# First cross attention: fewer small loads and another order of its first part; quantised network: row passes moved to GpSimd

## Chip, core and metric

The kernel runs on one core of one Trainium2 chip. The metric is the device time of the one launch in microseconds: the median of three runs stands for a kernel. PE is the matrix engine (TensorE; PEld its weight loads), DVE the vector engine, ACT the scalar engine, POOL GpSimd, SP the engine that issues the loads.

## What is computed

Two decoder layers on x (8 sequences of 256 tokens, 256 features), each an attention, a cross attention to a context of 1601 tokens of 128 features, and a feed-forward part, all with a layer norm in front and a residual sum behind. Two of the six parts matter here.

The first cross attention has 16 heads of 16 features. Queries and keys are normed per head; the last 16 context tokens are attended to apart, with weights of their own:

```
q  = ln(x @ Wq + bq, qn_w, qn_b)             # per head of 16
k  = ln(y_main @ Wk + bk, kn_w, kn_b);  v = y_main @ Wv + bv
k2, v2 = ln(y_dca @ Wkv_dca ..., kn_dca_w, kn_dca_b), ...
out = (softmax(q k' / 4) v + softmax(q k2' / 4) v2) @ Wo + bo
```

The quantised network (layer 1, in the place of its attention) takes 2048 rows:

```
xq = round(rms(x, g1) * 127 / max|.|);  y = xq @ ternary(w_gate)
h  = silu(y[:704]) * y[704:]
hq = round(rms(h, g2) * 127 / max|.|);  z = hq @ ternary(w_down)
```

## The kernel before

All stages run one after the other; each is a block in which every engine has a program of its own, written out by hand, and engines wait for each other by semaphores (`sem` lists them, `wait_ge` waits for a count). Within an engine the order of the text is the order of execution. `Chain.link` makes an engine wait for its own instruction before the next one. x stays on the chip from stage to stage (`keep_x`).

**`cross_attention_0`** (prefix `xa`). The heads are done in four groups (`NGR`) for each of the 8 sequences, so there are 32 rounds. A round projects the context to keys and values in four chunks (`project`, `take_keys` on DVE, `take_values` on ACT), sums the squares (`squares` on ACT, `sum_keys` on DVE), norms the keys (`weigh` and `norm_keys` on POOL: product with w13, power -1/2, two more passes), splits them into three bfloat16 parts (`split_first`, `split_second` on DVE, `first_third` on ACT, `third` on POOL), transposes them (`key_columns`: PE, drained by ACT), and takes the maxima of the scores in eight fills (`fill` on PE, `maximum` on DVE). In the steady loop these steps stand among the score and value products of the rounds before. Ahead of that loop stands the first part, which the change is about: all loads, constants, first norm of x, queries, and the keys of the first three groups.

The order of the first part before: SP issues 41 weight loads (`rows` broadcasts a vector to all partitions; L644), then the context of sequence 0 (`keys(0)`, L648). The key norm's weights w13 and b13 hold 13 slots of 16 numbers; each slot is loaded by itself (L661 to 664). DVE waits for all loads and for POOL's masks (L755, 756), then zeroes `va` (L757), centres the weights by head (L766 to 768), scales w13 and qnw, makes `qst` with its two mask columns (L774 to 777), sets `centred`; PE transposes the masks and the value bias, DVE copies the masks into two rows of every key tile (`kf`, L783 to 786), PE multiplies the bias by Wo, and DVE adds it to bo (L790). Only then DVE norms the first x (`rows(0)`, `row_norm(0)`, L796 to 804; the root is POOL's `row_root`). PE goes on with x columns, `queries` (L1122), `project_all(0)`, `query_columns`, `project_all(1)`, key columns of group 0, `project_all(2)`, key columns of group 1, and the eight fills of the first round, one set after the other.

**`bit_mlp`** (prefix `bit`). After the weights are made ternary and the moments of all rows of x are taken, 16 tiles of 128 rows go through `step(n, a)`, two buffers deep; a step also prepares the rows of tile n + 2. DVE does nearly everything between the products: `rows` (centre x and multiply by g1, L1943; maximum, L1945; scales; three passes of `quantise`, L1936 to 1938), h (L1961), product with g2 (L1965), maximum, `add` of the tile before, and `quantise` of h. POOL does one power a tile (L1889).

Of the kernel before, what the change touches and what calls it, by code (L numbers as in the profile page):

```python
# [16 lines left out]
P = 128  # L17
# [512 lines left out]
def cross_attention_0(nc, k, ctxT, wqd, bqd, wkvd, bkvd, wdcad, bdcad, qnwd, qnbd, knwd, knbd, dwd, dbd, wod, bod):  # L530
# [61 lines left out]
    with Scope(nc, "xa") as s:  # L592
# [16 lines left out]
        kv, kr, eps = s.sb("kv", [P, KT * G]), s.sb("kr", [P, KT * G]), s.sb("eps", [P, KT * G])  # L609
        hm = s.sb("hm", [P, 32])  # L610
# [12 lines left out]
        (weights, prepared, ctx_landed, masks, centred, ve_ready, rstd_ready, xn_ready, q_summed, q_ready, qst_ready, const_psum, consts,  # L623
# [4 lines left out]
            "qst_ready", "const_psum", "consts", "j_filled", "k_taken", "v_taken", "squared", "summed", "kw_ready", "z_ready", "rest_ready", "k1_ready",  # L628
# [10 lines left out]
        with nc.Block() as block:  # L639

            @block.sync
            def _(sp):
# [31 lines left out]
            LOADS = 11 + 2 * (KT - 1) + 6  # L674

            @block.gpsimd
            def _(pool):
# [75 lines left out]
            def _(dve):  # L753
                chain = Chain(dve, dve_chain)
                dve.wait_ge(weights, 16 * LOADS)  # L755
                dve.wait_ge(masks, 2)
                chain.link(nc.vector.memset(va[:, :, :, :, :], 0.0))  # L757
                chain.link(nc.vector.memset(va[:, :, :, :, HD:HD + 1], 1.0))
                for slot, mask in ((KT - 1, live_main), (KT, live_dca)):
                    z = va[:, :, slot, :, HD:HD + 1].rearrange("p g h o -> p g (h o)")  # L760
                    chain.link(nc.vector.tensor_scalar(z, z, mask[:, 0:1], None, ALU.mult))
                chain.link(nc.vector.tensor_tensor(bv[:, 0, :], bv[:, 0, :], bv[:, 1, :], ALU.add))
                for w in (wq[:, :, :].rearrange("p c (h d) -> p (c h) d", d=HD), bq[:, :].rearrange("p (h d) -> p h d", d=HD),
                          *(z[:, :].rearrange("p (h m d) -> p h m d", m=2, d=HD)[:, :, 0, :] for z in (wkv, wdca, bkv, btail))):
                    n = w.shape[1]
# [18 lines left out]
                for t in range(1, KT - 1):  # L784
                    nc.vector.tensor_copy(kf[:, :, t * P:t * P + P], kf[:, :, 0:P])
# [2207 lines left out]
```

## Time and profile before

| | us |
|---|---|
| median of 3 runs (4665.45 to 4672.73) | 4671.29 |
| the profiled execution | 4663.75 |
| its span, first to last instruction | 4662.0 |
| first part of the first cross attention, from its loads to its steady loop | 215 to 386 |
| quantised network, from its first rows | 1980 to 2147 |

Times in the rows below are from the start of that span. In a timeline a row is: start, duration, engine, line and operation, output and inputs, shape, count; in brackets how long the engine had been idle and what ended that. A window's row gives busy time and, in brackets, the number of instructions. In the views of a tile or a line, durations are ns, smallest, median and largest, and then the first and the last start.

### The profile page before, as it was taken

To read this page: it belongs to the slowest core of one execution; us is meant where nothing else is said; L and a number is where in the kernel's file an instruction comes from. 1 tells how busy PE (TensorE), PEld (TensorE's weight loads), DVE (VectorE), ACT (ScalarE), POOL (GpSimd) and SP (SyncE) were. 2 spreads that over 40 slices of the span, in tenths; PEclk is the share of its full clock that TensorE was granted. 3 is DMA by queue.
4 is the path that set the end of the run, shared out by engine and by line. 5 is a ranking of instruction groups with operands and counts; after the bars stand their busy time and mean duration, and the time that the engine had idled before them with its cause. 6 is when DMAs were issued, how large, how long until landed. Compare 5 with 4: busy or idle time off the path is not lost. (4 is left out here: it accounts for less than half of the span.)

```text
span 4662.0 us, 77368 instructions
## 1 busy us (share of the span) xinstructions
PE 4070.9 (87%) x26947; PEld 2890.5 (62%) x26947; DVE 2951.8 (63%) x5391; ACT 2625.2 (56%) x5477; POOL 1082.1 (23%) x692
## 2 busy tenths in 40 slices
PE   7738999999985699546999999999999999999798
PEld 4424555555543496213787787787777777788644
DVE  4346777777754424776666666666676666666575
ACT  4416777777874424423666666666666666666200
POOL 0035565655613402501000012111121111200000
PEclk9858999999997899766999999999999999999799
DMA  0000000000004288200000000000000000000000
GB/s 24 19 11 8 9 9 9 9 9 2 9 1 153 97 271 269 70 0 15 1 8 8 1 15 1 15 1 8 9 1 15 1 15 1 1 1 1 8 0 18
DMA packets 92256, 130.97 MB, mean 28 GB/s; under 512 B 15016, under 2 KB 80848, under 8 KB 90576
## 3 DMA queue, kind: packets, MB, share of 16 engines
q1 hardware_dynamic: 82704, 101.31, 6.8%
q0 software_dynamic: 9216, 25.18, 1.6%
q8 instruction: 211, 3.46, 0.3%
q14 instruction: 125, 1.02, 0.1%
HBM read 93.42 MB, written 33.03 MB: 27 GB/s over the span
## 5 line engine op out<-in xcount | busy, mean ns | idle before, releaser
L2550 PE MATMUL xb_pS<-xb_qe,xbw_eT 128*128 128x256 f32 x3328 | 845.4, 384 | 35.0 <-ACT xb_qe L2404 29.5
L2618 PEld LDWEIGHTS xb_pV<-xb_eK,xb_sc 128*128 128x128 f32 x6656 | 777.2, 192 | 56.9 <-issue 31.1
L2618 PE MATMUL xb_pV<-xb_eK,xb_sc 128*128 128x129 f32 x6656 | 783.2, 276 | 8.2 <-ACT xb_sc L2475 4.5
L2425 ACT ACTIVATE xb_sc<-xb_pS,xbw_rk 128x256 f32<-128x256 f32 x1536 | 637.9, 471 | 217.9 <-PE xb_pS L2550 200.5
L2550 PEld LDWEIGHTS xb_pS<-xb_qe,xbw_eT 128*128 128x128 f32 x3328 | 589.6, 192 | 143.1 <-issue 39.5
L2371 DVE TENSOR_TENSOR xb_sc<-xb_sc,xb_pM 128x1664 f32<-128x1664 f32 x256 | 471.7, 1884 | 126.4 <-PE xb_pM L2639 125.4
L1065 ACT ACTIVATE xa_probs<-xa_pS 128x512 f32<-128x512 f32 x832 | 453.4, 598 | 72.1 <-PE xa_pS L1196 54.6
L2475 ACT ACTIVATE xb_sc<-xb_sc 128x1664 f32<-128x1664 f32 x256 | 407.4, 1591 | 30.2 <-DVE xb_sc L2371 30.2
L877 DVE TENSOR_REDUCE xa_mpart<-xa_pA 128x1 f32<-128x1024 f32 x256 | 313.2, 1223 | 113.8 <-PE xa_pA L1169 111.5
L2313 DVE TENSOR_TENSOR xb_most<-xb_most,xb_sc 128x768 f32<-128x768 f32 x256 | 244.6, 956 | 209.3 <-ACT xb_sc L2425 206.9
L1207 PE MATMUL xa_pY<-xa_probs,xa_va 128*32 128x256 f32 x3584 | 280.5, 391 | 0.4 <-ACT xa_probs L1065 0.4
L705 POOL TENSOR_TENSOR xa_kr<-xa_kv,keep_minus_half 128x52 f32<-128x52 f32 x32 | 277.3, 8665 | 2.5
L1196 PE MATMUL xa_pS<-xa_qTs,xa_kT 98*128 98x256 bf16 x1664 | 262.9, 274 | 15.4 <-ACT xa_probs L1065 14.9
L2427 ACT ACTIVATE xb_sc<-xb_pS,xb_dead,xbw_rk 128x256 f32<-128x256 f32 x128 | 72.2, 564 | 360.8 <-PE xb_pS L2550 360.8
L2300 DVE TENSOR_REDUCE xb_kss<-xb_sq 128x4 f32<-128x512 f32 x260 | 177.8, 684 | 144.5 <-ACT xb_sq L2410 137.8
L2534 PE MATMUL xb_pS<-xbw_wk,xbw_eT 128*128 128x512 f32 x520 | 265.7, 593 | 0.0
L994 ACT ACTIVATE xa_kT<-xa_pT 96x1024 bf16<-96x1024 bf16 (+1 forms) x224 | 215.4, 962 | 34.5 <-PE xa_pT L1159 29.0
L2245 POOL TENSOR_TENSOR xb_kss<-xb_kss,xb_eps 128x16 f32<-128x16 f32 x65 | 14.2, 218 | 946.1 <-DVE xb_kss L2300 946.1
L1196 PEld LDWEIGHTS xa_pS<-xa_qTs,xa_kT 98*128 98x128 bf16 x1664 | 142.0, 97 | 132.2 <-ACT xa_probs L1065 59.3
L2410 ACT ACTIVATE xb_sq<-xb_pS 128x512 f32<-128x512 f32 x324 | 193.0, 596 | 54.6 <-PE xb_pS L2534 47.5
L2246 POOL TENSOR_TENSOR xbw_rk<-xb_kss,keep_minus_half 128x16 f32<-128x16 f32 x65 | 188.8, 2905 | 5.1
L2253 POOL TENSOR_TENSOR xb_qss<-xb_qss,xb_eps 128x8 f32<-128x8 f32 x32 | 6.6, 205 | 754.7 <-DVE xb_qss L2295 754.7
(482 smaller groups left out, 7047.0 us busy)
## 6 DMA issues: line engine op xcount, KB each, us to landing
exp_wa<-in_moe_w13T SPq DMA_DIRECT2D x64, 352.0 KB, 4.5
expert_in<-route_zeros SPq DMA_DIRECT2D x4, 2048.0 KB, 20.0
exp_xs<-expert_in SPq DMA_DIRECT2D x64, 128.0 KB, 3.5
expert_out<-exp_yo SPq DMA_DIRECT2D x64, 128.0 KB, 3.7
xbw_eT<-in_ctxT SPq DMA_DIRECT2D x8, 800.5 KB, 4.4
xa_eT<-in_ctxT SPq DMA_DIRECT2D x8, 792.5 KB, 4.1
xb_eK<-in_ctx_rows SPq DMA_DIRECT2D x8, 768.0 KB
exp_wb<-in_moe_w2T SPq DMA_DIRECT2D x64, 88.0 KB
```

The lines of the kernel that those rows point to most:

```text
L705: chain.link(nc.gpsimd.tensor_tensor(kr[:, :], kv[:, :], k.minus_half[:, 0:KT * G], ALU.pow))
L877: nc.vector.tensor_reduce(mpart[:, t, i, 0:1], pA[:, :, :].rearrange("p a n -> p (a n)"), AX.X, ALU.max).then_inc(a_free, 1)
L1065: nc.scalar.activation(probs[:, (g * KT + kt) % 2 * 2 + half, :], pS[:, half, :], ACT.Exp, scale=SCALE).then_inc(probs_ready, 1)
L1196: last = pe.matmul(pS[:, half, a * S:(a + 1) * S], kT[:, g, 2 * half + a, kt * P:kt * P + P], qTs[:, g % 2, 2 * half + a, :], start=True, ...
L1207: last = pe.matmul(pY[PAD * i:PAD * i + PAD, lo:lo + S], va[:, g, slot, i, :], pr, start=slot in (0, KT), stop=slot >= KT - 1, tile_positi ...
L2313: chain.link(nc.vector.tensor_tensor(most[:, :, :], most[:, :, :], sc[:, par, 3 + 3 * part:6 + 3 * part, :], ALU.max))
L2371: nc.vector.tensor_tensor(z, z, pM[:, 1, t * P:(t + 1) * P].unsqueeze(1).to_broadcast([P, KT, P]), ALU.subtract).then_inc(sub_ready, 1)
L2425: ins = nc.scalar.activation(dst, src, ACT.Copy, scale=r)
L2475: nc.scalar.activation(z, z, ACT.Exp).then_inc(probs_ready, 1)
L2534: pe.matmul(pS[:, at_, :], eT[:, par, t * P:t * P + P], wk[:, g * C:(g + 1) * C], start=True, stop=True).then_inc(filled, 1)
L2550: last = pe.matmul(pS[:, at_, (kt % 2) * S:(kt % 2) * S + S], eT[:, epar, kt * P:kt * P + P], qe[:, par, :], start=True, stop=True)
L2618: last = pe.matmul(pV[:, t, 0:HD + 1], sc[:, sp_, kt, t * P:(t + 1) * P], eK[:, par, kt, 0:HD + 1], start=kt == 0, stop=kt == KT - 1)
```

## The change

In `cross_attention_0`:

```diff
-                for t in range(KT - 1):
-                    rows(w13[:, t, :], knwd)
-                    rows(b13[:, t, :], knbd)
+                rows(w13[:, 0, :], knwd)
+                rows(b13[:, 0, :], knbd)
...
-            LOADS = 11 + 2 * (KT - 1) + 6
+            LOADS = 11 + 2 + 6
```

POOL takes the first root ahead of its wait for `centred`, and no longer weighs and norms group 0:

```diff
+                row_root(0)
                 pool.wait_ge(centred, 1)
-                row_root(0)
                 norm_queries(0)
-                for m in range(3):
+                third(0)
+                for m in (1, 2):
                     weigh(m)
```

DVE no longer waits for the loads first. Its constants are taken apart, and it norms the keys of group 0 itself (the old block L755 to 791 is gone from its place):

```diff
+                chain.link(nc.vector.memset(qst[:, :, :, :], 0.0))
+                ...
+                nc.vector.tensor_scalar(qst[:, 0, 1, ROWS + 1:KR], live_dca[:, 0:1], 1.0, None, ALU.mult).then_inc(marked, 1)
                 rows(0)
                 row_norm(0)
+                chain.link(nc.vector.memset(va[:, :, :, :, :], 0.0))
+                ...
+                dve.sem_inc(prepared, 1)
+                kf = kT[ROWS:KR, :, :, :].rearrange("p g h n -> p (g h) n")
+                dve.wait_ge(const_psum, 1)
+                ...
+                dve.sem_inc(consts, 1)
+                dve.wait_ge(weights, 16 * LOADS)
+                ...
+                dve.sem_inc(centred, 1)
+                chain.link(nc.vector.tensor_tensor(bv[:, 0, :], bv[:, 0, :], bv[:, 1, :], ALU.add))
+                for z in (w13, b13):
+                    for lo, hi in ((1, 2), (2, 4), (4, 8), (8, KT - 1)):
+                        chain.link(nc.vector.tensor_copy(z[:, lo:hi, :], z[:, 0:hi - lo, :]))
+                    chain.link(nc.vector.tensor_scalar(z[:, KT - 1, :], z[:, KT - 1, :], live[:, 0:1], None, ALU.mult))
+                chain.link(nc.vector.tensor_scalar(w13[:, :, :], w13[:, :, :], root, None, ALU.mult))
+                ...
+                nc.vector.tensor_copy(y[:, 0, :, :], bvs).then_inc(consts, 1)
                 take_queries(2)
...
                 sum_keys(0)
+                dve.wait_ge(summed, 1)
+                chain.link(nc.vector.tensor_tensor(kv[:, :], kv[:, :], eps[:, :], ALU.add))
+                rsqrt(nc, chain, kr[:, :], kv[:, :], room[:, :])
+                chain.link(nc.vector.tensor_tensor(kw[:, :, :, :], kk[:, :, :, :], w13[:, :, :].unsqueeze(2).to_broadcast([P, KT, G, HD]), ALU.mult))
+                dve.sem_inc(kw_ready, 1)
+                ...
+                split_first(0, 1)
+                split_second(0)
                 split_queries(0, 0, 8)
...
                 sum_keys(1)
+                dve.wait_ge(const_psum, 2)
+                chain.link(nc.vector.tensor_copy(yT[:, :, 0:P], pA[:, 0, 0:DC * P].rearrange("p (c n) -> p c n", c=DC)))
+                dve.sem_inc(consts, 1)
+                dve.wait_ge(const_psum, 3)
+                nc.vector.tensor_tensor(bo[:, :], bo[:, :], pA[:, 1, 0:D], ALU.add).then_inc(consts, 1)
                 split_first(1, 6 + 7)
```

ACT waits for `prepared` 2 in place of loads and `centred`. PE transposes the masks as soon as they are `marked`, waits for `consts` 1, then does x columns; the loads and `centred` are waited for ahead of the queries, and the bias product and the key columns of group 1 move:

```diff
                 x_columns(0, 1)
+                pe.wait_ge(weights, 16 * LOADS)
+                pe.wait_ge(centred, 1)
                 queries(2)
...
                 project_all(1)
+                pe.wait_ge(consts, 2)
+                ...
+                last.then_inc(const_psum, 1)
+                pe.wait_ge(consts, 3)
+                for c in range(DC):
+                    last = pe.matmul(pA[:, 1, 0:D], yT[:, c, 0:P], wo[:, c, :], start=c == 0, stop=c == DC - 1)
+                last.then_inc(const_psum, 1)
                 for i in range(7):
                     key_columns(0, 0, i, 6 + i + 1)
                 project_all(2)
-                for i in range(7):
-                    key_columns(1, 1, i, 13 + i + 1)
-                pe.wait_ge(consts, 2)
+                pe.wait_ge(consts, 4)
                 for f in range(FILLS):
+                    if f < 7:
+                        key_columns(1, 1, f, 13 + f + 1)
                     fill(0, 0, f, 0)
                     fill(0, 0, f, 1)
```

In `bit_mlp`, xg, am, inv and hg get a second buffer, and POOL the row passes:

```diff
+                def weigh(n, a):
+                    chain.link(nc.gpsimd.tensor_tensor(xg[:, a, :], k.x[:, n, :], mv[:, n, 0:1].to_broadcast([P, D]), ALU.subtract))
+                    nc.gpsimd.tensor_tensor(xg[:, a, :], xg[:, a, :], g1[:, :], ALU.mult).then_inc(xg_ready, 1)
+
+                def quantise_rows(n, a):
+                    pool.wait_ge(scale_ready, n + 1)
+                    if not first(n, 2):
+                        pool.wait_ge(xqT_psum, n - 1)
+                    z = xg[:, a, :]
+                    chain.link(nc.gpsimd.tensor_tensor(z, z, inv[:, a:a + 1].to_broadcast([P, D]), ALU.mult))
+                    chain.link(nc.gpsimd.tensor_scalar(z, z, MAGIC, MAGIC, ALU.add, ALU.subtract))
+                    nc.gpsimd.tensor_scalar(xq[:, a, :], z, 127.0, -128.0, ALU.min, ALU.max).then_inc(xq_ready, 1)
...
                 def step(n, a):
+                    chain.restart()
+                    if not final(n, 2):
+                        weigh(n + 2, a)
+                    pool.wait_ge(h_ready, n + 1)
+                    if not first(n, 2):
+                        pool.wait_ge(hq_ready, n - 1)
+                    nc.gpsimd.tensor_tensor(hg[:, a, :], h[:, a, :], g2[:, :], ALU.mult).then_inc(hg_ready, 1)
                     pool.wait_ge(ms2_ready, n + 1)
                     nc.gpsimd.tensor_tensor(rs2[:, a:a + 1], ms2[:, a:a + 1], k.minus_half[:, 0:1], ALU.pow).then_inc(rs2_ready, 1)
+                    if not final(n, 2):
+                        quantise_rows(n + 2, a)
```

On DVE `rows` keeps the maximum and the scales, behind a wait for `xg_ready`, and comes right after h; the maximum of hg waits for `hg_ready`, and the three passes over h stay:

```diff
-                    chain.link(nc.vector.tensor_tensor(hg[:, :], h[:, a, :], g2[:, :], ALU.mult))
+                    if not final(n, 2):
+                        dve.wait_ge(h_ready, n + 1)
+                        rows(n + 2, a)
                     dve.wait_ge(ss_ready, n + 1)
                     ...
+                    dve.wait_ge(hg_ready, n + 1)
...
-                    if not final(n, 2):
-                        rows(n + 2, a)
```

## Rows read from the trace of the kernel before

**Rows 1.** Windows of the two stages: us, busy time by engine, granted clock, DMA
```profile
215.00:386.00 171.00, 60.15 (x289) 41.07 (x290) 67.20 (x121) 24.50 (x37) 59.67 (x31) 0.51 0.08 20
...
1980.00:2147.00 167.00, 82.66 (x320) 33.83 (x320) 130.93 (x337) 45.86 (x96) 8.81 (x16) 0.60 0.00 0
```

**Rows 2.** Timeline of the cross attention's start: POOL, SP, DVE
```profile
217.71 0.19 POOL L689 TENSOR_TENSOR xa_live<-xa_live_main,xa_live_dca 128x1 f32<-128x1 f32 x1
...
221.41 0.46 SPq L644 DMA_DIRECT2D xa_w<-in_xa_kn_w  x1
...
245.34 6.03 DVE L757 MEMSET xa_va<- 128x7168 f32 x1 [32.70 <-issue]
```

**Rows 3.** Timeline from the constants to the first queries
```profile
253.19 0.69 DVE L766 TENSOR_REDUCE xa_hm<-xa_wq 128x32 f32<-128x512 f32 x1
...
261.87 1.36 DVE L774 MEMSET xa_qst<- 128x1568 uint32 x1 [0.39 <-DVE xa_qnw L773]
...
265.16 1.23 DVE L783 COPY xa_kT<-xa_pT 2x2048 bf16<-2x2048 bf16 x1 [1.09 <-PE xa_pA L1099]
...
274.35 0.42 DVE L787 COPY xa_yT<-xa_pA 128x256 f32<-128x256 f32 x1
...
277.57 0.89 DVE L796 BATCH_NORM_STATS2 xa_stats<-keep_x 128x6 f32<-128x256 f32 x2
...
279.98 0.74 DVE L804 TENSOR_SCALAR xa_xn<-keep_x,xa_mv,xa_rstd 128x256 f32<-128x256 f32 x2 [0.89 <-POOL xa_rstd L693]
...
282.34 3.40 PE L1122 MATMUL xa_pT<-xa_wq,xa_xnT 128*128 128x256 f32 x8 [0.77 <-ACT xa_xnT L994]
...
285.78 0.69 DVE L810 TENSOR_TENSOR xa_q<-xa_pT,xa_bq 128x512 f32<-128x512 f32 x1 [5.06 <-PE xa_pT L1122]
```

**Rows 4.** Timeline from the first keys' norm to the second keys
```profile
297.55 1.93 POOL L699 TENSOR_TENSOR xa_kw<-xa_kk,xa_w 128x832 f32<-128x832 f32 x1
...
299.86 8.75 POOL L705 TENSOR_TENSOR xa_kr<-xa_kv,keep_minus_half 128x52 f32<-128x52 f32 x1
...
308.41 2.02 PE L1141 MATMUL xa_pK<-xa_wkv,xa_eT 128*128 128x128 f32 x8
...
312.34 0.59 DVE L863 CAST xa_kst<-xa_kw 128x832 bf16<-128x832 f32 x1 [3.00 <-POOL xa_kw L708]
...
312.97 1.03 DVE L865 TENSOR_TENSOR xa_rest<-xa_kw,xa_kst 128x832 f32<-128x832 f32 x1
...
314.95 0.42 DVE L844 TENSOR_TENSOR xa_kk<-xa_pK,xa_bkv 128x256 f32<-128x256 f32 x1
```

**Rows 5.** Timeline of the self attention, one instruction of its root on DVE
```profile
92.53 0.21 DVE L92 SCALAR_TENSOR_TENSOR sa_rs<-sa_room,sa_rs 128x48 f32<-128x48 f32 x1
```

**Rows 6.** Line L823 of the query split, in the whole trace
```profile
L823 DVE CAST xa_qst<-xa_q x16: 275/281/865, 298.8 to 1262.9; 128x256 bf16<-128x256 f32 x16
```

**Rows 7.** Timeline of the key columns and of the first maxima
```profile
323.25 1.09 PE L1159 MATMUL xa_pT<-keep_ident_bf,xa_kst 128*96 128x128 bf16 x8
...
336.86 0.66 PE L1159 MATMUL xa_pT<-keep_ident_bf,xa_kst 128*96 128x128 bf16 x4 [1.11 <-ACT xa_kT L994]
...
338.82 0.59 DVE L863 CAST xa_kst<-xa_kw 128x832 bf16<-128x832 f32 x1 [12.84 <-POOL xa_kw L708]
...
364.89 1.22 DVE L877 TENSOR_REDUCE xa_mpart<-xa_pA 128x1 f32<-128x1024 f32 x1 [12.44 <-PE xa_pA L1169]
...
382.50 0.68 DVE L879 TENSOR_REDUCE xa_mpart<-xa_pB 128x1 f32<-128x512 f32 x1
```

**Rows 8.** Tile h of the quantised network, all 16 tiles
```profile
L1961 DVE SCALAR_TENSOR_TENSOR bit_h<-bit_pY,bit_dq,bit_sg x16: 949/950/952, 1989.5 to 2135.4; 128x704 f32<-128x704 f32 x16
...
L1965 DVE TENSOR_TENSOR bit_hg<-bit_h,bitw_g x16: 891/892/894, 1990.5 to 2136.4; 128x704 f32<-128x704 f32 x16
```

**Rows 9.** Window of the quantised network, instructions on tile xg: us, DVE busy, clock, DMA
```profile
1980.00:2147.00 167.00, 29.37 (x80) 0.60 0.00 0
```

**Rows 10.** Tile xg of the quantised network, its maximum
```profile
L1945 DVE TENSOR_REDUCE bit_am<-bit_xg x16: 419/420/421, 1980.6 to 2123.4; 128x1 f32<-128x256 f32 x16
```

More of the change, by code:

```diff
@@ L621, in cross_attention_0 @@
         pTb = pT[:, :].bitcast(BF16)
-        (weights, prepared, ctx_landed, masks, centred, ve_ready, rstd_ready, xn_ready, q_summed, q_ready, qst_ready, const_psum, consts,
+        (weights, prepared, ctx_landed, masks, centred, ve_ready, rstd_ready, xn_ready, q_summed, q_ready, qst_ready, const_psum, consts, marked,
          j_filled, k_taken, v_taken, squared, summed, kw_ready, z_ready, rest_ready, k1_ready, k2_ready, dup_ready, k2_copied, k3_ready, a_filled,
@@ L762, in _ @@
[L762 to L765, printed above, removed]
-                    chain.link(nc.vector.tensor_reduce(hm[:, 0:n], w, AX.X, ALU.add))
-                    chain.link(nc.vector.tensor_scalar(hm[:, 0:n], hm[:, 0:n], 1.0 / HD, None, ALU.mult))
-                    chain.link(nc.vector.tensor_tensor(w, w, bcast(hm[:, 0:n], HD), ALU.subtract))
@@ L769, in _ @@
-                chain.link(nc.vector.tensor_scalar(w13[:, KT - 1, :], w13[:, KT - 1, :], live[:, 0:1], None, ALU.mult))
-                chain.link(nc.vector.tensor_scalar(b13[:, KT - 1, :], b13[:, KT - 1, :], live[:, 0:1], None, ALU.mult))
-                root = float(HD) ** 0.5
-                chain.link(nc.vector.tensor_scalar(w13[:, :, :], w13[:, :, :], root, None, ALU.mult))
-                chain.link(nc.vector.tensor_scalar(qnw[:, :], qnw[:, :], root, None, ALU.mult))
-                chain.link(nc.vector.memset(qst[:, :, :, :], 0.0))
@@ L787, in _ @@
-                chain.link(nc.vector.tensor_copy(yT[:, :, 0:P], pA[:, 0, 0:DC * P].rearrange("p (c n) -> p c n", c=DC)))
-                dve.sem_inc(consts, 1)
-                dve.wait_ge(const_psum, 2)
-                chain.link(nc.vector.tensor_tensor(bo[:, :], bo[:, :], pA[:, 1, 0:D], ALU.add))
-                dve.sem_inc(consts, 1)
                 fl = lambda a: a.rearrange("p n h d -> p (n h) d")
@@ L988, in _ @@
             def _(act):
-                act.wait_ge(weights, 16 * LOADS)
-                act.wait_ge(centred, 1)
+                act.wait_ge(prepared, 2)
                 def columns(dst, src, at):
@@ L1092, in _ @@
             def _(pe):
-                pe.wait_ge(weights, 16 * LOADS)
-                pe.wait_ge(centred, 1)
+                pe.wait_ge(marked, 1)
                 for i in range(2):
-                    pe.transpose(pTb[0:KR, i * P:i * P + P], qst[:, 0, i, :], k.ident_bf[:, :])
-                bias = y[:, 0, :, :].rearrange("p h d -> p (h d)")
-                for c in range(DC):
-                    last = pe.transpose(pA[:, 0, c * P:c * P + P], bias[:, c * P:c * P + P], k.ident[:, :])
+                    last = pe.transpose(pTb[0:KR, i * P:i * P + P], qst[:, 0, i, :], k.ident_bf[:, :])
                 last.then_inc(const_psum, 1)
                 pe.wait_ge(consts, 1)
-                for c in range(DC):
-                    last = pe.matmul(pA[:, 1, 0:D], yT[:, c, 0:P], wo[:, c, :], start=c == 0, stop=c == DC - 1)
-                last.then_inc(const_psum, 1)
                 def empty(at):
```

90 lines of the change are left out of this document (52 added, 38 removed).

## Prediction, made before the changed kernel was built or timed

> **What bounds the kernel now.** The chain that ended last only goes back into the last stage, the sparse experts, which the change leaves alone. So I read the two stages that it does touch, first as windows: busy time of each engine and granted clock. In the first 171 us of the first cross attention nothing is the bottleneck: PE works 60 of 171 us, DVE 67, POOL 60, ACT 25, at a mean granted clock of 0.51, the 1.2 GHz level [rows 1]. Such a stretch is a chain of waits that hop between engines, and what shortens the chain shortens the kernel. In the quantised network DVE works 131 of 167 us and POOL 9 [rows 1]: there DVE is the bottleneck. Neither stage has work of another stage beside it, so a microsecond won in it is one off the end.
>
> The second view is the timeline of each stretch, read for what ended each wait. POOL's masks are complete at 217.90, yet DVE's first instruction comes at 245.34 after 32.70 us of idleness, because its first wait is for all 41 loads [rows 2]. Then DVE alone works through constants until 277, PE and ACT behind it [rows 3]; then POOL's power of 52 elements (8.75 us) holds the first keys [rows 4].
>
> **The loads.** The loop issues w13 and b13 24 times, now twice: 22 issues at 0.46 us [rows 2], 10 us. If the landing moves with the last issue, the weights are there at 235 instead of 245.3. The two loads of the first context, queued behind them on SP, also come 10 us sooner; nobody waits for them before 250. Below, the saving may be nothing, if the 16 DMA engines and not the issue set the landing; that is a rival.
>
> **The constants.** DVE now starts at 217.9, when the masks are there. Ahead of the weights it does, in order: the masked queries, 1.4 us of memset and three short ones, 1.9 [rows 3]; the first row norms, from 277.57 to 280.72 with POOL's root inside, 3.15 [rows 3]; the value memsets, from 245.34 to 253.19 less one addition of 0.7 that moves, 7.1 [rows 2, 3]; the mask rows of the keys, 265.16 to 274.35, 9.2 [rows 3]. Sum 21.35, so `consts` reaches 1 at 239.3. PE waits there before its x columns, which cost nothing, since they and ACT's copy (under 2 us) lie under what follows. The weights at 235 are covered by 4 us; without that cover the landing is late next. Then the centring, 253.19 to 261.48, 8.3 less some 0.8 of mask and scale instructions that move behind it: 7.45, so `centred` comes at 246.8. The query products take 3.44 to the bias addition (282.34 to 285.78) [rows 3]; DVE fills w13 and b13 meanwhile, 13 instructions of 0.2 to 0.3 and an addition of 0.7, 3.5: a tie, nothing on the path. The bias addition moves from 285.78 to 250.3, a gain of 35.5.
>
> **The first key norm on DVE.** Everything to the sum of squares shifts by 35.5: the sum ends at 263.3 instead of 298.8. Before, the result came 13.5 us later, at 312.3 [rows 4]. Now DVE adds, takes a root by bit trick and three Newton rounds (12 instructions at about 0.24 with their gaps, by the 48-element row of 0.21 [rows 5]: 2.9) and runs three passes of 832 elements at 1.03 [rows 4]: with gaps 6.1, done at 269.4. But DVE used to split the queries under POOL's power; that work now follows. First the split of the keys (312.34 to 314.95, 2.6 [rows 4]): 272.0. Then the query split and its columns: before, 9.64 us from the first cast at 298.77 to PE's next projection at 308.41 [rows 4, 6], 0.58 of it a hold that I come to below; now beside POOL's third part of the keys (two more microseconds), with a hold of some 1.5: 10.6, projection at 282.6, the second keys at 284.7 instead of 314.95. The gain has shrunk to 30.2: 43 had been there, 13 is given back.
>
> **The bias product between.** PE now does it behind the second projection, waiting for DVE (`consts` 3) and DVE for PE (`const_psum` 2 and 3). Behind PE's wait stand the key columns, and for them ACT; behind DVE's waits stands the second split. DVE is free when the second sums end, 2.7 after the place of the key columns (323.25 [rows 7]), so at 295.8; copy and four products add 2.6. The key columns start at 298.4 (gain 24.9), and their last is filled 14.3 later, as before (336.86 with 0.66, from 323.25): 312.7. POOL's second norm, which ended the wait at 338.82 [rows 7], is done at 308.6 and no longer last. So the second split starts at 312.75: gain 26.0.
>
> **Key columns under the maxima.** Before, seven sets of key columns, 14.3 us as above, then eight fills and maxima from 364.89 to 383.18 [rows 7], one in 2.35 with PE idle a third of it. Interleaved, PE has 1.6 of products and 1.1 of transposes a round, some 2.65 at this clock. The first maximum falls from 338.9 (364.89 less 26.0) by six sets of 2.2 to 325.7, but DVE is free only at 326.4; seven rounds and the last pair then end at 346.2 instead of 383.2. **The first part: 37.** At the 2.4 GHz level the round would be DVE's 1.22 and 0.68 [rows 7], some 5 us more; I stay with the level of rows 1.
>
> **The quantised network.** From tile to tile it takes 9.73 us, (2135.4 - 1989.5)/15 [rows 8]. DVE loses the product with g2, 0.89 [rows 8], and of the 1.84 a tile on xg (29.37/16 [rows 9]) all but the maximum of 0.42 [rows 10]; with 0.15 of gaps 2.46: 7.27. POOL has no row for these sizes. Its multiplications cost 0.19 at one element [rows 2] and 1.93 at 832 [rows 4], 2.1 ns an element, so at most 0.73 for 256 and 1.67 for 704. For the two-operation passes, which no row shows, the ends are 0.19 and two such instructions in one, 1.5; I take 0.65, nearest the one-pass row. POOL then has 6 us of work a tile, less than DVE. The product on POOL is 0.8 longer than on DVE, but DVE does the next tile's maximum and scales in that time.
>
> Not free is the company. A DVE cast that normally takes 0.28 took 0.865 at 298.8 [rows 6], ending only when POOL's instruction of 297.55 to 299.48 did [rows 4]. DVE's three passes over 704 elements, of the same kind, now meet POOL's five of 0.65 to 0.73. Each can wait up to 0.6, or not at all if POOL is between instructions; I take 1.0 a tile for the three, the middle. That makes 8.3 for 13 steps and 7.3 for the last two, where POOL quantises no more rows: 122.5 instead of 145.9, 23.4 less. The first tile goes through POOL, and its first projection waits behind the second tile's transposes: 2 later. Register waits in the loop, a bound of 0.1 a step: 1.4. **The second part: 20**; ends 5 (passes of 1.5, POOL then about as long as DVE, and whole holds) to 33 (no holds).
>
> The Trainium skill, SBUF — State Buffer, section "Who interferes with whom", speaks against this edit: a DVE instruction in a two-port mode, or with two inputs in SBUF, and a GpSimd one block each other fully, for the whole instruction, whoever comes first. By that rule the three passes would wait for whole POOL instructions, and the second part would be worth 8. The cast's row agrees with the blocking; whether POOL holds on through its own dispatch time no row shows.
>
> **Sum.** 37 + 20 = 57 off. The profiled execution took 4663.75 (span 4662.0) and would take 4607; it lies 7.5 below the median of the three runs, 4671.29, from which I forecast 4614.
>
> **Rivals.** *Whole holds.* 1.9 a tile instead of 1.0, 13 times: 12 us back, 4626. For it the cast, ended with POOL's instruction; against it that its wait ended 0.1 sooner. *No holds.* 13 more off, 4601; the cast speaks against it. *The loads' landing is not the issue's.* The removed loads do nothing, the centring starts at 245.3 and not 239.3: 6 back, 4620. Against it: small loads at an even pace. *POOL becomes the bound, slower.* If its two-operation passes run element by element as the power does, the tile is 4.9, its other seven instructions with gaps, plus twice the pass; from 2.4 a pass the network stops gaining, from about 3.7 all of the first part is eaten. At the power's 8.75 [rows 4] a tile takes 22.4, 14 times 12.7 more: 4812. For it: POOL's price depends on the operation (8.75 for 52 elements beside 1.93 for 832). Against it: addition and minimum are not powers.
>
> **How the numbers follow.** The forecast, at either clock level, 0.48; whole holds 0.20; no holds 0.15; landing 0.08; POOL passes of 1.5 to 2.5, which leave the first part alone or a little less, 4634 to 4645, 0.06; the slower one 0.03. The forecast's own range is 4603 to 4626. Down to 4594, no holds less the spread of runs (7 us), and up to 4645, the end of the slow passes, the other cases are in, and little more than 1 in 10 is out. A measurement here tells 0.2%, 9 us, from no change: faster 0.94, same 0.03, slower 0.03.
>
> **What would show it.** DVE's first instruction in the cross attention near 218; the weights near 235, before the mask rows end; the bias addition near 250; the second keys near 285; the first maximum near 326 and maxima 2.65 apart; tiles 8.3 apart and casts on DVE longer than before where POOL works. I am wrong if DVE idles before the centring, if the maxima end after 352, or if POOL's passes are above 1 us.

## The result and the profile after

The changed kernel took 4595.59 us (median of 4 runs, 4594.06 to 4607.58) beside 4669.0 for the kernel before (4665.45 to 4672.73): a ratio of 0.9848, 95% interval 0.9829 to 0.9867, 73 us off. The forecast was 4614, 57 off. The execution that was profiled is the slowest of the four, 4607.58, 56.2 below the profiled one of before. Its self attention ended 2.4 us later than before's, and its experts, from their first statistics to their last sum, took 545.4 us instead of 538.4; the change touches neither, and in the profiles below the experts took 536.0 to 540.5. So the two traces are compared stage by stage, each from its own start: 2.37 us are taken off a time of after where it stands beside one of before.

Two stretches of the trace, as windows (us, busy time of PE, PEld, DVE, ACT and POOL with the number of instructions, granted clock, DMA share, GB/s). The first has the length of the one in [rows 1]; the second runs from the first instruction on rows in the quantised network to its last addition, 136 us where 167 had been:

```profile
215.00:386.00 171.00, 92.12 (x644) 62.00 (x644) 99.95 (x186) 54.45 (x89) 63.61 (x33) 0.64 0.08 24
1955.00:2091.00 136.00, 76.90 (x320) 31.43 (x320) 102.36 (x256) 44.94 (x96) 95.25 (x112) 0.64 0.00 0
```

The same 171 us hold half again as much of PE's and DVE's work and twice as much of ACT's: the chain lost some of its waits, and the steady loop now begins inside this window. In the network POOL now works 95 us beside DVE's 102.

The front of the cross attention, from the timeline of after:

```profile
220.68 1.36 DVE L876 MEMSET xa_qst<- 128x1568 uint32 x1 [5.68 <-POOL xa_live L689]
...
243.53 0.69 DVE L899 TENSOR_REDUCE xa_hm<-xa_wq 128x32 f32<-128x512 f32 x1
...
254.93 0.69 DVE L775 TENSOR_TENSOR xa_q<-xa_pT,xa_bq 128x512 f32<-128x512 f32 x1 [0.17 <-PE xa_pT L1127]
...
266.07 1.02 DVE L817 TENSOR_REDUCE xa_kv<-xa_sqk 128x52 f32<-128x832 f32 x1 [1.37 <-ACT xa_sqk L1027]
...
275.70 1.95 POOL L713 TENSOR_TENSOR xa_kst<-xa_rest,xa_kst 128x832 bf16<-128x832 f32 x1 [8.89 <-DVE xa_kst L834]
...
275.94 1.85 DVE L788 CAST xa_qst<-xa_q 128x256 bf16<-128x256 f32 x1
...
288.63 0.42 DVE L809 TENSOR_TENSOR xa_kk<-xa_pK,xa_bkv 128x256 f32<-128x256 f32 x1 [1.13 <-PE xa_pK L1146]
...
315.93 0.59 DVE L828 CAST xa_kst<-xa_kw 128x832 bf16<-128x832 f32 x1 [13.29 <-PE xa_pT L1164]
...
329.48 1.21 DVE L842 TENSOR_REDUCE xa_mpart<-xa_pA 128x1 f32<-128x1024 f32 x1
...
333.11 1.03 PE L1174 MATMUL xa_pA<-xa_kT,xa_qT 96*128 96x512 bf16 x2
...
334.18 1.22 DVE L842 TENSOR_REDUCE xa_mpart<-xa_pA 128x1 f32<-128x1024 f32 x1 [0.53 <-PE xa_pA L1174]
...
337.39 0.60 PE L1174 MATMUL xa_pA<-xa_kT,xa_qT 96*128 96x512 bf16 x2 [0.44 <-DVE xa_mpart L842]
...
343.81 1.23 DVE L842 TENSOR_REDUCE xa_mpart<-xa_pA 128x1 f32<-128x1024 f32 x1
...
344.95 0.68 DVE L844 TENSOR_REDUCE xa_mpart<-xa_pB 128x1 f32<-128x512 f32 x1
```

Read it against [rows 2, 3, 4, 7]. DVE does not wait for the loads any more: it begins the centring (243.53) with no wait ahead of it. The bias addition, 285.78 before, is at 254.93. The second keys, 314.95 before, are at 288.63; the second split (of the second keys, into their bfloat16 parts), 338.82 before, at 315.93, after 13.29 us of idleness that PE's key columns ended. And PE's fill of 1.03 us takes 0.60 from 335 on, which is the other clock level. The maxima end at 345.6 where they ended at 383.2.

The quantised network, by groups of DVE's instructions between the first h and the last (busy us, mean ns, then the idle time before them and what ended it), of before:

```profile
L1965 DVE TENSOR_TENSOR bit_hg<-bit_h,bitw_g 128x704 f32<-128x704 f32 x15 | 13.4, 892 | 0.5
...
L1936 DVE TENSOR_SCALAR bit_hg<-bit_hg,bit_inv 128x704 f32<-128x704 f32 x15 | 8.7, 577 | 0.0
L1937 DVE TENSOR_SCALAR bit_hg<-bit_hg 128x704 f32<-128x704 f32 x15 | 7.9, 527 | 0.5
L1938 DVE TENSOR_SCALAR bit_hq<-bit_hg 128x704 bf16<-128x704 f32 x15 | 7.9, 527 | 0.5
...
L1967 DVE TENSOR_SCALAR bit_ms<-bit_ss 128x1 f32<-128x1 f32 x15 | 2.3, 154 | 10.0 <-ACT bit_hsq L1997 9.9
```

and of after:

```profile
L2017 DVE TENSOR_REDUCE bit_am<-bit_hg 128x1 f32<-128x704 f32 x15 | 13.3, 883 | 3.3 <-POOL bit_hg L1935 3.2
L2024 DVE TENSOR_SCALAR bit_hq<-bit_hg 128x704 bf16<-128x704 f32 x15 | 12.4, 824 | 0.5
L2023 DVE TENSOR_SCALAR bit_hg<-bit_hg 128x704 f32<-128x704 f32 x15 | 10.7, 711 | 0.5
L2022 DVE TENSOR_SCALAR bit_hg<-bit_hg,bit_inv 128x704 f32<-128x704 f32 x15 | 9.8, 651 | 0.5
...
L2014 DVE TENSOR_SCALAR bit_ms<-bit_ss 128x1 f32<-128x1 f32 x15 | 2.2, 150 | 2.4 <-ACT bit_hsq L2047 2.3
```

The busy column shows the hold, the time that a DVE instruction waits for one of POOL: the three passes over 704 elements take 32.9 us instead of 24.5, 8.4 in 15 tiles. The idle column shows what the busy one can't: before, DVE stood 9.9 us waiting for ACT's squares; now the next rows' maximum and scales lie in that wait and 2.3 are left. Tile h comes at 1966.16 to 2079.33, 7.54 apart instead of 9.73.

### The profile page after: what moved, and what is told of

Same layout as the page of the kernel before. It is cut to its first block and busy times, and to the rows that moved or that the text cites. A ratio compares the mean times of both kernels' runs of the same rounds, so it can differ in the third digit from the quotient of the medians.

```text
span 4605.9 us, 77430 instructions
## 1 busy us (share of the span) xinstructions
PE 4071.2 (88%) x26947; PEld 2892.1 (63%) x26947; DVE 2931.9 (64%) x5335; ACT 2627.2 (57%) x5477; POOL 1155.4 (25%) x783
## 3 DMA queue, kind: packets, MB, share of 16 engines
q14 instruction: 126, 1.03, 0.1%
## 5 line engine op out<-in xcount | busy, mean ns | idle before, releaser
L1201 PE MATMUL xa_pS<-xa_qTs,xa_kT 98*128 98x256 bf16 x1664 | 263.7, 274 | 15.3 <-ACT xa_probs L1077 14.8
L1006 ACT ACTIVATE xa_kT<-xa_pT 96x1024 bf16<-96x1024 bf16 (+1 forms) x224 | 215.5, 962 | 38.4 <-PE xa_pT L1164 33.3
```

The costliest lines, as they stand in the source:

```text
L1201: last = pe.matmul(pS[:, half, a * S:(a + 1) * S], kT[:, g, 2 * half + a, kt * P:kt * P + P], qTs[:, g % 2, 2 * half + a, :], start=True, ...
```

## Experiments

Every run is set against runs of the kernel before on the same chip. A difference from after is that of the two ratios to before (after's is 0.9848), times 4669. The runs' intervals are 0.13 to 0.15% to either side and after's is 0.19%, so that a difference under some 11 us is not told by the times. It is read from the traces, as a shift counted from the end of the self attention (the start of its last sum).

**The two stages by themselves.** In `e1_front_only` the function `bit_mlp` is that of before, in `e2_bit_only` the function `cross_attention_0` is.

> The cross attention as after, the quantised network as before. If the parts stand alone, this kernel gains what the trace of after shows for its stage: the first sequence's sum 40 us sooner after the stage's start, of which the trace of after lost 5.8 again in the steady loop, at three drops of the granted clock (0.96, 0.91, 0.96 in 40 us each). If these drops belong to the new order, they are here too and the kernel takes 4669 - 35 = 4634; if they were chance, they are elsewhere or gone and it takes 4629. Rival: the front part's gain is given back in the steady loop altogether (the loop is bound by something that the earlier start does not move): then the stage's end moves by less than 20 us and the kernel takes over 4649.

> The quantised network as after, the cross attention as before. If the parts stand alone: 30.4 off, 4639, with tiles 7.5 apart, DVE's three passes of 704 elements at 0.65, 0.71 and 0.82 on the mean instead of 0.58, 0.53 and 0.53. Rival: DVE and POOL meet otherwise when the stage starts elsewhere, tiles 8.2 or more apart (the prediction's size), 4649. Front alone and this one together should make 65 to 73 of the whole change's 73; if they make less than 60, something outside the two stages gained.

The first took 0.9918 (0.9904 to 0.9931), 4627.79; the second 0.9933 (0.9919 to 0.9947), 4634.07. By medians that is 37 and 31 off, together 68 of the whole change's 73: the parts stand alone, and nothing shows that anything outside the two stages gained. In the first, the sum for the first sequence came 40.0 us sooner after the stage's start (40.5 in after), and 2.8 of it was lost again in the steady loop. The granted clock fell twice there (0.91 in 20 us each), in after three times, in the traces of before and of `e2_bit_only` not at all and once. PE idles about 2 us five times in the loop, some 130 us apart, in all four, and the drops stand at such places (607 and 867 in after). Why the clock falls at some of these waits and not at others was not tried.

**The loads.** `e3_loads_back` loads slot by slot again; the copies on DVE stay.

```diff
-                rows(w13[:, 0, :], knwd)
-                rows(b13[:, 0, :], knbd)
+                for t in range(KT - 1):
+                    rows(w13[:, t, :], knwd)
+                    rows(b13[:, t, :], knbd)
```

> The whole change, but w13 and b13 loaded slot by slot again (the copies that fill them stay). In the trace of after the last weight load is issued at 228.0 and needs 4.4 us; DVE asks for the weights only at 243.5, so 11 us of the 15 by which they came sooner are cover. Theory: the weights land 30 us after the stage's first load, as before, at 247.7 on the scale of after; DVE idles some 4 us ahead of the centring, and 4 us (0.09%) is all that the removed loads are worth. Rival: they are worth the whole 10 us of their issue, and everything behind the centring comes 10 us later. Second rival: the landing is set by the other loads, and nothing moves.

The ratio is 0.985 (0.9835 to 0.9865), not to be told from after's. The trace shows the difference, in the timeline of DVE:

```profile
242.30 1.22 DVE L894 COPY xa_kT<-xa_pT 2x2048 bf16<-2x2048 bf16 x1
246.41 0.69 DVE L900 TENSOR_REDUCE xa_hm<-xa_wq 128x32 f32<-128x512 f32 x1 [2.89 <-DMA xa_b<-in_xa_kn_dca_b]
```

DVE idles 2.89 us for the last load ahead of the centring, where after idles nothing; the second split comes 2.3 later. The 22 loads that went, the first thing that the change's words name, are worth some 3 us of 40. With all of them back the bias addition still comes 30.5 us sooner than in before: what is left as the source of that gain is that DVE makes its constants ahead of its wait for them. No run put this wait back by itself.

**The first key norm.** `e4_pool_norm` gives it back to POOL, and DVE splits the queries ahead of the keys, as before.

```diff
-                third(0)
-                for m in (1, 2):
+                for m in range(3):
                     weigh(m)
...
-                dve.wait_ge(summed, 1)
-                ...
-                                        ALU.add).then_inc(z_ready, 1)
-                split_first(0, 1)
-                split_second(0)
                 split_queries(0, 0, 8)
                 ...
                     query_columns(i, 3 + i)
+                split_first(0, 1)
+                split_second(0)
```

> The whole change, but the first key norm on POOL again and DVE's query split ahead of the key split, as before. Theory (a step off one chain lands on another): the sum of squares ends at 267.1, the query split follows at once, the query columns and the projection come 9 us sooner, POOL's norm ends at 281.5 and the key split at 284.1; the first product of the second keys is taken at 284.2 instead of 288.6: 4.4 us sooner, and all behind it. So the norm on DVE is worth nothing here and costs 4 us: 4591. Rival: the norm on DVE is what brings the second keys forward; with POOL's 13.5 us instead of 6.1 they come 7 us later, 4603.

It took 4590.12, 0.9837 (0.9823 to 0.985). DVE's timeline, in which the self attention ended 2.38 sooner than in after's:

```profile
263.28 1.02 DVE L816 TENSOR_REDUCE xa_kv<-xa_sqk 128x52 f32<-128x832 f32 x1 [1.37 <-ACT xa_sqk L1018]
264.45 2.01 DVE L787 CAST xa_qst<-xa_q 128x256 bf16<-128x256 f32 x1
...
269.89 0.68 DVE L797 COPY xa_qT<-xa_pT 96x1024 bf16<-96x1024 bf16 x1
...
279.18 0.59 DVE L827 CAST xa_kst<-xa_kw 128x832 bf16<-128x832 f32 x1 [3.01 <-POOL xa_kw L708]
...
281.78 0.42 DVE L808 TENSOR_TENSOR xa_kk<-xa_pK,xa_bkv 128x256 f32<-128x256 f32 x1
```

With POOL at the norm, the query split and PE's columns lie under it, DVE idles only 3.01, and the second keys come at 281.78, 69.8 after the self attention's end, against 74.3 in after. The norm on DVE is 6.2 us instead of 14.8 here (13.5 in before), and yet it costs 4.5: what had stood under POOL's norm now stands behind DVE's. By the ratios it is 5, less than the runs can tell apart by themselves; the trace has the mechanism.

**Key columns under the maxima.** `e5_no_interleave` puts the seven sets ahead of the fills again.

```diff
                 project_all(2)
+                for i in range(7):
+                    key_columns(1, 1, i, 13 + i + 1)
                 pe.wait_ge(consts, 4)
                 for f in range(FILLS):
-                    if f < 7:
-                        key_columns(1, 1, f, 13 + f + 1)
```

> The whole change, but the second group's seven sets of key columns stand ahead of the eight fills again, as before. Theory: in the trace of after DVE takes the third group's last keys at 326.95 and ends the maxima at 345.63, 18.7 us; with the two stretches one after the other it is 14.3 of key columns and eight maxima 2.35 apart, 33.3 as before (349.83 to 383.2): 14.7 us slower, 4610. Rival: as the prediction had it, interleaving saves 11 (the gain goes from 26.0 to 37), 4607. Second rival: with PE at the 2.4 GHz level in that stretch the serial order costs 8 or less, 4603.

4611.39, 0.9877 (0.9862 to 0.9893): 14 slower than after. From DVE's last take of the third keys to the end of the maxima it takes 33.3 us, in after 18.7 (326.95 to 345.63):

```profile
327.29 0.22 DVE L809 TENSOR_TENSOR xa_kk<-xa_pK,xa_btail 128x64 f32<-128x64 f32 x1 [1.94 <-PE xa_pK L1148]
...
359.96 0.68 DVE L844 TENSOR_REDUCE xa_mpart<-xa_pB 128x1 f32<-128x512 f32 x1
```

The windows of this trace show a part of why it is more than the 11 of the prediction:

```profile
325.00:335.00 10.00, 5.38 (x36) 4.21 (x36) 1.59 (x3) 4.63 (x7) 6.88 (x3) 0.50 0.00 1
335.00:345.00 10.00, 5.78 (x29) 2.82 (x27) 2.12 (x3) 3.65 (x4) 7.56 (x3) 0.50 0.00 0
345.00:355.00 10.00, 5.93 (x13) 0.94 (x12) 7.87 (x9) 0.00 (x0) 0.00 (x0) 0.50 0.01 2
```

PE works 5.4 to 5.9 of each 10 us here and stays at a granted 0.50, the 1.2 GHz level. In after, the same stretches have:

```profile
325.00:335.00 10.00, 8.98 (x45) 5.12 (x45) 5.62 (x8) 4.63 (x7) 7.22 (x3) 0.51 0.00 1
335.00:345.00 10.00, 6.48 (x47) 2.70 (x44) 9.49 (x12) 3.65 (x4) 7.23 (x3) 1.00 0.01 2
```

PE was busy for 9 of 10 us between 325 and 335, and the granted clock is 1.00, the 2.4 GHz level, in the next ten. In this pair of kernels the higher level came with the interleaving. The other part is the size of a round, from one maximum over 1024 to the next. At the lower level it is 2.35 us in after (329.48 to 334.18, two rounds), as without interleaving, and not the 2.65 of the prediction; at the higher level it is 1.93 (334.18 to 343.81, five rounds). By that some 2 us of the 14.6 are the clock's, an estimate from the five rounds, and the rest is overlap. Of the steps that a run took back one by one this is the largest.

**The bias product.** `e6_bias_later` spreads it over the first key columns: transposes behind the second set, products behind the fourth and fifth.

```diff
-                for c in range(DC):
-                    last = pe.transpose(pA[:, 0, c * P:c * P + P], bias[:, c * P:c * P + P], k.ident[:, :])
-                ...
                 for i in range(7):
                     key_columns(0, 0, i, 6 + i + 1)
+                    if i == 1:
+                        for c in range(DC):
+                            last = pe.transpose(pA[:, 0, c * P:c * P + P], bias[:, c * P:c * P + P], k.ident[:, :])
+                        last.then_inc(const_psum, 1)
+                    if i in (3, 4):
+                        c = i - 3
+                        pe.wait_ge(consts, 3)
+                        prod = pe.matmul(pA[:, 1, 0:D], yT[:, c, 0:P], wo[:, c, :], start=c == 0, stop=c == DC - 1)
+                        ...
```

> The whole change, but PE does the bias product inside the first group's key columns: its transposes behind the second set, its two products behind the fourth and fifth, where PE idles 1.1 us a set. Theory: the key columns start at 297.7 instead of 302.0, their last set ends at 311.6, and the second key split then waits for POOL's norm, which ends at 312.5, instead of starting at 315.9: 3.4 us sooner, 4592. Rival: the products take their 2 us from the key columns themselves, and the split moves by 1 us or less: no change that shows.

4592.99, 0.9841 (0.9828 to 0.9855), from after's not to be told by runs. In the trace the second split starts 97.9 after the self attention's end instead of 101.6, 3.7 sooner, and its wait is now ended by POOL's norm and no longer by the key columns: as expected, POOL is late next.

```profile
309.95 0.59 DVE L828 CAST xa_kst<-xa_kw 128x832 bf16<-128x832 f32 x1 [3.86 <-POOL xa_kw L708]
```

**The mask rows.** `e7_mask_rows_late` moves the 11 middle copies behind the addition to bo.

```diff
-                for t in range(1, KT - 1):
-                    nc.vector.tensor_copy(kf[:, :, t * P:t * P + P], kf[:, :, 0:P])
...
-                nc.vector.tensor_tensor(bo[:, :], bo[:, :], pA[:, 1, 0:D], ALU.add).then_inc(consts, 1)
+                chain.link(nc.vector.tensor_tensor(bo[:, :], bo[:, :], pA[:, 1, 0:D], ALU.add))
+                for t in range(1, KT - 1):
+                    last = nc.vector.tensor_copy(kf[:, :, t * P:t * P + P], kf[:, :, 0:P])
+                chain.link(last)
+                dve.sem_inc(consts, 1)
```

> The whole change, but the 11 middle copies of the mask rows (6.74 us on DVE ahead of the centring) stand behind the addition to bo, where DVE idles 13.3 us. Theory: the weights have landed by 232.4, so the centring starts at 236.8 instead of 243.5, all behind it comes 6.7 sooner, and the copies lie under the key columns: 4589. Rival: the weights land later than the issues say (at 239 or later), and DVE now waits for them: 4 us at most. Second rival: the copies and POOL's norm of the second keys slow each other, and the second split comes no sooner: no change.

4590.33, 0.9833 (0.9819 to 0.9846), again not to be told from after's by runs. Its timeline:

```profile
237.53 0.69 DVE L897 TENSOR_REDUCE xa_hm<-xa_wq 128x32 f32<-128x512 f32 x1
...
296.66 6.77 DVE L939 COPY xa_kT<-xa_kT 2x2048 bf16<-2x2048 bf16 x11
309.92 0.59 DVE L828 CAST xa_kst<-xa_kw 128x832 bf16<-128x832 f32 x1 [6.49 <-PE xa_pT L1166]
```

The centring has no wait ahead of it and starts 6.7 sooner (22.55 after the self attention's end, 29.21 in after), and so does the second split. The copies take the same 6.77 and use up half of an idleness of 13.

**What blocks what.** `e8_meetings` computes nothing of the reference: it loads and stores x, and between that it lets POOL and DVE meet.

```diff
+                for op in pool_ops:
+                    for _ in dve_ops:
+                        pool.wait_ge(go, n)
+                        op().then_inc(done, 1)
...
+                    for op in dve_ops:
+                        dve.sem_inc(go, 1)
+                        for _ in range(5):
+                            chain.link(op())
+                        dve.wait_ge(done, n)
```

> Nothing of the reference but the load and the store of x: POOL runs seven forms of instruction, and beside each of them DVE runs five times each of four forms over 704 elements (cast to bfloat16, tensor_scalar with two operations, tensor_tensor, maximum). In the trace of after a cast of 0.29 took 1.85 beside POOL's subtraction of 1.95 with a bfloat16 operand, and POOL's kept its time; in the network DVE's passes of 0.53 to 0.58 took 0.70 to 0.93 beside POOL's passes of 0.40 to 0.89, and POOL's multiplications were stretched too (0.61 to 0.77, 0.72 to 0.89). Theory A (the first to come blocks, whole): beside every POOL form of two inputs the DVE pass that meets it ends with it, and POOL keeps its time. Theory B (they share, both stretched): DVE passes of 0.8 to 0.95 all along, POOL 20 to 30% longer. Theory C (the form decides): some POOL forms block DVE, others share, and the maximum and the power are in nobody's way. By A the network's holds were short only because its POOL instructions are.

Instructions of one DVE line in the stretch where they meet one POOL form (smallest, median and largest of the five, ns; first and last start). One of the five meets POOL's instruction, the others run free:

```profile
L157 DVE TENSOR_SCALAR mt_o<-mt_a x5: 526/527/2305, 31.3 to 35.3; 128x704 f32<-128x704 f32 x5
...
L157 DVE TENSOR_SCALAR mt_o<-mt_a x5: 526/527/1247, 90.9 to 94.4; 128x704 f32<-128x704 f32 x5
...
L157 DVE TENSOR_SCALAR mt_o<-mt_a x5: 527/528/1136, 126.4 to 129.3; 128x704 f32<-128x704 f32 x5
...
L157 DVE TENSOR_SCALAR mt_o<-mt_a x5: 526/528/665, 153.2 to 155.5; 128x704 f32<-128x704 f32 x5
...
L158 DVE TENSOR_TENSOR mt_o<-mt_a,mt_b x5: 891/893/2673, 36.0 to 41.5; 128x704 f32<-128x704 f32 x5
...
L158 DVE TENSOR_TENSOR mt_o<-mt_a,mt_b x5: 891/892/893, 130.0 to 133.7; 128x704 f32<-128x704 f32 x5
...
L159 DVE TENSOR_REDUCE mt_am<-mt_a x5: 885/886/887, 42.6 to 46.3; 128x1 f32<-128x704 f32 x5
```

and POOL's own, from the timeline:

```profile
31.28 1.94 POOL L160 TENSOR_TENSOR mt_w<-mt_p,mt_q 128x832 f32<-128x832 f32 x1 [2.23 <-DVEq L196]
...
90.90 3.11 POOL L163 TENSOR_SCALAR mt_w<-mt_p 128x832 f32<-128x832 f32 x1 [0.55 <-DVEq L196]
...
126.38 0.79 POOL L165 MEMSET mt_w<- 128x832 f32 x1 [2.77 <-DVEq L196]
```

Beside POOL's product of 1.94 the pass of 0.527 takes 2.305: it waits 1.78, all but 0.16 of POOL's instruction, which keeps its own time (1.94 beside the maximum too). So it is with the subtraction of 1.76 with a bfloat16 operand (a wait of 1.60) and the product with a broadcast operand of 1.57 (1.42). Of POOL's pass of 3.11 with an addition and a subtraction only 0.72 stands in DVE's way, as much as of the 0.88 of the pass with a minimum and a maximum; of the memset of 0.79, 0.61 for the one-input pass and nothing for DVE's product; of the power of 8.67, 0.14 at most. DVE's maximum waits for nothing. Theory C, then: A's hold, whole but for 0.15 to 0.18, for every POOL form except the pass with an addition and a subtraction and the power. Sharing as in theory B shows in no row; where POOL was first, the most that its instruction is stretched is 3.11 for 2.99. The Trainium skill, SBUF — State Buffer, section "Who interferes with whom", says that whoever is first blocks the other fully, that a DVE product waits only where POOL's instruction reads SBUF, and that a DVE reduction never does: these rows agree in each, except that two of POOL's forms, the power and the pass with addition and subtraction, held DVE for far less than the whole of their recorded time.

The network fits that. In 8 of 15 tiles DVE's passes take about 0.70, 0.82 and 0.93; the last two are 0.53 and a wait of 0.29 and 0.40, which are POOL's two instructions of weighing (0.61 and 0.72 when they run alone) less 0.32 each, where the forms of 832 elements lost 0.15 to 0.18; why, no run shows. POOL waits as well when DVE was first: 2.26 instead of 1.94 beside a cast that was already running in this run, 0.77 and 0.89 instead of 0.61 and 0.72 in the network.

**All of it together.** `e9_best` has the edits of e4, e6 and e7 (the copies behind the second sums), takes two of the second keys ahead of the first key split (ACT's takes of the values follow that order), and lets POOL zero `va`.

```diff
+                chain.link(nc.gpsimd.memset(va[:, :, :, :, :], 0.0))
+                ...
+                pool.sem_inc(prepared, 1)
...
+                take_keys(1, 1, 0)
+                take_keys(1, 1, 1)
                 split_first(0, 1)
                 split_second(0)
+                take_keys(1, 1, 2)
+                take_keys(1, 1, 3)
```

> The three steps that paid, together with two more of their kind: key norm on POOL, with the key split between the second and third takes of the second keys; bias product inside the key columns; mask-row copies behind the second sums; and va filled by POOL (7.1 us off DVE ahead of the centring). Theory, against after: centring at 232.5, bound by the weights (11 sooner); second keys 19.6 sooner (11 and 8.6 from the query split going first); key columns 23.6 sooner; the second split waits for both key columns and POOL's norm at 292 to 293 on the scale of after, 23 sooner than 315.9: 4573. Rival: POOL, with the fill of va (6 us), three norms and two thirds, becomes the bound of the part, and of the 23 only 12 remain: 4584. Second rival: the memset on POOL holds DVE's copies up by its own length: 6 back, 4579.

4575.31 (4572.78 to 4580.0), 0.9809 (0.9795 to 0.9822): 90 below before, 18 below after. Its timeline:

```profile
222.46 6.07 POOL L728 MEMSET xa_va<- 128x7168 f32 x1
...
222.54 6.70 DVE L774 TENSOR_SCALAR xa_xn<-keep_x,xa_mv,xa_rstd 128x256 f32<-128x256 f32 x2 [0.82 <-POOL xa_rstd L693]
...
231.91 0.69 DVE L896 TENSOR_REDUCE xa_hm<-xa_wq 128x32 f32<-128x512 f32 x1 [0.15 <-DVE xa_kT L890]
...
268.05 0.42 DVE L814 TENSOR_TENSOR xa_kk<-xa_pK,xa_bkv 128x256 f32<-128x256 f32 x1 [1.13 <-PE xa_pK L1144]
...
291.19 0.59 DVE L833 CAST xa_kst<-xa_kw 128x832 bf16<-128x832 f32 x1 [2.64 <-POOL xa_kw L708]
```

The second split comes 79.1 after the self attention's end, in after 101.6: 22.5 of the 23 expected. The first two rows show the hold at its worst: DVE's norm of x, 0.74 in after, waits out POOL's memset and takes 6.70. So of the 7.1 that DVE was spared, 6.0 came back as a hold, and the centring came 9.4 sooner than in after and not 11.

**The product on DVE.** `e10_product_dve` leaves the rows' passes on POOL and takes the product with g2 back.

```diff
-                    nc.gpsimd.tensor_tensor(hg[:, a, :], h[:, a, :], g2[:, :], ALU.mult).then_inc(hg_ready, 1)
...
+                    dve.wait_ge(h_ready, n + 1)
+                    chain.link(nc.vector.tensor_tensor(hg[:, a, :], h[:, a, :], g2[:, :], ALU.mult))
                     if not final(n, 2):
-                        dve.wait_ge(h_ready, n + 1)
                         rows(n + 2, a)
```

> The whole change, but in the quantised network the product with g2 is DVE's again (0.89 a tile); the rows' passes stay on POOL. Theory: in the trace of after DVE waited 3.2 us in all for POOL's product; DVE now does 15 times 0.93 more and waits no longer for it, 10.7 us slower, 4606. Rival: the product's hold on DVE's passes goes too and ACT's squares, for which DVE waited 9.9 before and 2.3 after, are late anyway: no change.

4600.59, 0.986 (0.9845 to 0.9875), 6 above after, less than the runs tell apart; by the traces the tiles are 7.75 apart instead of 7.54, 3.1 us in all. DVE's work grew by 13.5 and lost the 3.2 of waiting for POOL, but the three passes fell from 32.9 to 29.1: POOL, without the product, meets them less. Expected were 10.7, since the holds were left out. Most of the network's gain comes from the rows.

## Why the prediction was right, and where it was not

The mechanism of the front held: its steps came in the order forecast and within some 2 us of their times, up to the first maximum. Predicted and measured, the latter less 2.37: DVE's start 217.9, 218.3; `centred` 246.8, 248.6; the bias addition 250.3, 252.6; the norm on DVE 6.1, 6.2; the second keys 284.7, 286.3; the key columns 298.4, 299.6; the second split 312.75, 313.6; the first maximum 326.4, 327.1. The 1 to 2 us that run through it arose at the constants, where DVE idled 1.44 ahead of the memset of `va`; in before such a wait would lie inside the 32.70.

*The loads* came sooner than said, and it mattered little. The last weight load was issued at 227.97 and needed 4.4 us where it had needed 7.8: 230 on the scale of before, not 235. DVE asks 11 us later, at 243.5, so the rival on the landing could not decide anything (e3: 3 us).

*The first key norm on DVE.* The prediction had 13 of its 43 given back, to the query split behind it. It stopped there. The other half of the comparison, what the old order would give from the new start, is 4.5 us better (e4): this part of the change is a loss inside a gain.

*Key columns under the maxima* was mis-sized: 11 forecast, 14.6 in the trace of e5 and 14 by its ratio. A round was put at 2.65 and is 2.35 at the lower clock; and the prediction stayed at that clock and put some 5 us aside for the higher, while the clock rose at about 334. So the maxima ended at 343.3, not 346.2. The first sequence came 40.5 sooner, not 37; 5.8 of that was gone at the stage's end in the profiled execution, 2.8 in e1.

*The quantised network* is the step that failed in size: 20 forecast, 30.3 measured between the experts' last sum and the next stage's first statistics. The term of 2 for the late start is what it measured: 40.5 us from the experts' last sum to the first h instead of 38.5. No row shows the register waits of 1.4. Two terms were off. The hold was put at 1.0 a tile, 13.0 in all, in the middle between none and whole; it measured 8.4. And the 7.27 of a tile without holds (6.98 measured, 7.54 less 0.56) was taken by subtracting what DVE no longer does; it did not see that the 9.9 us in which DVE waited for ACT's squares would be filled by the rows' maximum and scales, 7.6 us more, against 3.2 of a new wait for POOL's product that was taken as covered. POOL's passes went as bounded: 1.68 for the product (1.67), and 1.07 and 0.40 for the two-operation passes (0.65 each). The 1.07 is over the 1 us that the prediction named as a sign of being wrong; together the two take 0.17 more than forecast, and POOL, with 84.9 us of work from the first h to the last beside DVE's 94.9, did not become the bound.

*Whole holds* as a rival was priced at 1.9 a tile, which left the network 8 us, and given 0.20. In kind it was right: e8 shows whole holds for most of POOL's forms. Its price was wrong: a pass waits for the rest of the POOL instruction that it meets, not for all of it, and POOL's longest pass holds for a part of its time only.

The time lies below the forecast's own range (4603 to 4626) and inside the whole one (4594 to 4645), whose lower end was set aside for no holds. Holds there were, so that it came inside is in part luck. Of the 18 us below the forecast 10 are the network's and 3.5 the first sequence's, of which the steady loop gave back 2.8 to 5.8. The rest no stage shows; it is within the interval of the ratio, 9 us to either side.

## What to carry to other kernels

A step that moves to a faster engine is worth its time less what had run underneath it; lay the old order and the new one out from the same start, to the end of the next joint step, before calling the shorter duration a gain. Where work leaves a busy engine, read its idle column too: whatever moves may fall into a wait that stood there, and a sum of removed durations misses that. And ask of a load when its reader wants it: here 22 issues were removed, and what paid was that the reader started on something else.

## What the runs showed of the hardware

How long a POOL instruction blocks DVE depends on its form far more than on its length: of 1.94 us of product 1.78, of 3.11 us of float pass 0.72, of 8.67 us of power 0.14 at most, and a memset of 6.07 held a DVE pass of two instructions for 6. Work with two inputs on POOL belongs beside DVE's maxima, which wait for none of it. And with the key columns under the maxima PE's granted clock rose to the 2.4 GHz level at about 334 us, where it had stayed at 1.2 until 391 before.
